# A new issue order on all six queues, and TensorE's unread products of the opening removed

### What does this kernel compute?

```python
x = x + tanh(g_xattn) * xattn(layernorm(x), ctx, Wq, Wkv, Wout)   # causal softmax over 256 keys, 16 heads of 32
# feed-forward on layernorm(x): every row of x, of the weights and of h quantised by its largest magnitude
gate_up = einsum('bsh,oh->bso', xq, w1q)                          # 2 * 1408 columns
h = silu(gate) * up
x = x + tanh(g_ffn) * einsum('bsi,oi->bso', quantise(h), w2q)
```

### What does the change do?

Steps of all queues are put in another order, in opening, slot and ending; the steps themselves, their buffers and their semaphores are as before. Two parts stand out. `spare` is deleted with its ten calls, 31 matmuls of 512 columns; the five inside `score_pair` and the twenty in the closing stay. On ScalarE all exponentials of the last batch now come ahead of the first `silu`, where five silus stood among them before. On TensorE in the ending the last batch's score pairs each come later among the `gate_up` steps, and in the opening six `scores` follow one another. The core of the diff, first ScalarE's slot and ending, then TensorE's opening, slot and ending:

```diff
                 def slot(b):
+                    norm2(b - 2, 0)
                     exps(b, 0)
                     copy_v(b + 1, 1)
-                    exps(b, 1)
-                    norm2(b - 2, 0)
                     norm2(b - 2, 1)
                     high_q(b + 2, 0)
+                    exps(b, 1)
                     high_o(b - 1, 0)
+                    norm1(b + 3, 0)
+                    exps(b, 2)
+                    high_q(b + 2, 1)
+                    exps(b, 3)
+                    norm1(b + 3, 1)
                     high_o(b - 1, 1)
-                    high_q(b + 2, 1)
-                    exps(b, 2)
-                    exps(b, 3)
...
                     exps(B - 1, 0)
                     exps(B - 1, 1)
-                    exps(B - 1, 2)
                     norm2(B - 3, 0)
                     norm2(B - 3, 1)
+                    exps(B - 1, 2)
+                    exps(B - 1, 3)
                     high_o(B - 2, 0)
-                    exps(B - 1, 3)
+                    high_o(B - 2, 1)
+                    exps(B - 1, 4)
+                    exps(B - 1, 5)
+                    exps(B - 1, 6)
+                    copy_u(B - 1, 0)
+                    exps(B - 1, 7)
                     silu(0, 0)
                     silu(0, 1)
-                    exps(B - 1, 4)
                     silu(0, 2)
-                    high_o(B - 2, 1)
-                    exps(B - 1, 5)
-                    exps(B - 1, 6)
-                    exps(B - 1, 7)
+                    copy_u(B - 1, 1)
                     silu(1, 0)
                     silu(1, 1)
-                    copy_u(B - 1, 0)
-                    copy_u(B - 1, 1)
                     silu(1, 2)
...
 
-                def spare(bank, n):
-
-                    if bank == 2:
-                        pe.wait_ge(s["k_copied"], 1)
-                    for i in range(n):
-                        pe.matmul(psum[:, bank, :], wkv_hi[:, 0:P], wkv_hi[:, 0:H], start=True, stop=True)
-
                 def opening():
                     transposed(0, 0)
+                    pe.wait_ge(s["t_copied"], 1)
+                    transposed(0, 1)
                     keys(0, 0)
+                    keys(0, 1)
                     values(0, 0)
                     values(0, 1)
-                    pe.wait_ge(s["t_copied"], 1)
-                    transposed(0, 1)
-                    keys(0, 1)
                     queries(0, 0)
                     queries(0, 1)
                     pe.wait_ge(s["t_copied"], 2)
@@ -1765,27 +1758,22 @@
                     queries(0, 3)
                     pe.wait_ge(s["q_lo"], 2)
                     transposed(1, 0)
-                    spare(0, 3)
-                    spare(0, 3)
                     pe.wait_ge(s["t_copied"], 3)
                     transposed(1, 1)
-                    spare(0, 9)
                     scores(0, 0)
                     scores(0, 1)
+                    scores(0, 2)
+                    scores(0, 3)
+                    scores(0, 4)
+                    scores(0, 5)
                     pe.wait_ge(s["q_lo"], 1)
                     queries(1, 0)
-                    scores(0, 2)
-                    scores(0, 3)
                     queries(1, 1)
-                    scores(0, 4)
-                    scores(0, 5)
                     pe.wait_ge(s["t_copied"], 4)
                     queries(1, 2)
+                    queries(1, 3)
...
-                    score_pair(b, 7)
                     scores(b + 1, 14)
                     scores(b + 1, 15)
+                    score_pair(b, 7)
                     output(b - 1, 1, 0)
+                    maxima_rows(b + 1)
                     output(b - 1, 1, 1)
-                    maxima_rows(b + 1)
                     weigh(b, 2)
...
-                    output(B - 3, 1, 1)
                     pe.wait_ge(s["max_done"], 2 * NHEAD * (B - 1) + 30)
                     maxima_rows(B - 1)
-                    weigh(B - 2, 2)
-                    weigh(B - 2, 3)
-                    score_pair(B - 1, 0)
+                    output(B - 3, 1, 1)
                     pe.wait_ge(s["u_copied"], 2 * (B - 1))
                     gate_up(0, 0, 0, 4)
                     pe.wait_ge(s["mt_copied"], B - 1 + 1)
                     gate_up(0, 0, 1, 0)
+                    pe.wait_ge(s["max_done"], 2 * NHEAD * (B - 1) + 32)
+                    broadcast(B - 2, 0)
                     pe.wait_ge(s["x1_done"], 2 * (B - 3) + 2)
                     gate_up(0, 1, 0, 6)
-                    score_pair(B - 1, 1)
+                    score_pair(B - 1, 0)
                     pe.wait_ge(s["x1_done"], 2 * (B - 3) + 1)
                     gate_up(0, 1, 1, 7)
-                    pe.wait_ge(s["max_done"], 2 * NHEAD * (B - 1) + 32)
-                    broadcast(B - 2, 0)
+                    pe.wait_ge(f["a_done"], 1)
+                    gate_up(0, 2, 0, 4)
                     pe.wait_ge(f["c_done"], 1)
                     broadcast(B - 2, 1)
-                    score_pair(B - 1, 2)
-                    pe.wait_ge(f["a_done"], 1)
-                    gate_up(0, 2, 0, 4)
+                    score_pair(B - 1, 1)
                     pe.wait_ge(s["on_done"], 2 * (B - 2) + 1)
                     gate_up(0, 2, 1, 1)
```

More of the change, by code:

```diff
@@ L430, in opening @@
                     load_weights(2)
+                    spread_q_hi(2, 0)
+                    spread_q_hi(2, 1)
+                    move_weights(1)
                     spread_q_lo(2, 0)
                     spread_q_lo(2, 1)
-                    spread_q_hi(2, 0)
-                    spread_q_hi(2, 1)
+                    spread_q_hi(2, 2)
+                    load_context(3)
+                    spread_q_hi(2, 3)
+                    load_rows(4)
                     spread_q_lo(2, 2)
-                    load_context(3)
                     spread_q_lo(2, 3)
                     spread_k_hi(2, 0)
[L439 to L442, removed]
                     spread_k_lo(2, 0)
@@ L487, in ending @@
                     load_x(2)
+                    store_xq(B - 4)
+                    load_x(3)
                     load_x1(0)
+                    load_x1(1)
+                    load_x(4)
+                    load_x1(2)
                     load_residual(B - 2)
                     load_w2()
-                    load_x(3)
-                    load_x(4)
+                    store_x1(B - 2)
+                    load_x(5)
+                    load_x(6)
                     store_xq(B - 3)
+                    load_residual(B - 1)
                     turn(0)
[L495 to L498, removed]
                     turn(1)
                     turn(2)
-                    load_x(6)
+                    store_xq(B - 2)
                     store_x1(B - 1)
+                    turn(3)
                     load_x(7)
-                    store_xq(B - 2)
-                    turn(3)
-                    load_x1(2)
+                    store_out(0)
                     turn(4)
-                    store_out(0)
                     store_out(1)
@@ L762, in ending @@
                     quantise(B - 3, 0)
+                    product(0, 0)
+                    product(0, 1)
+                    product(0, 2)
                     product(1, 0)
@@ L979, in opening @@
                     copy_t(1, 0)
+                    weights(0)
                     high_t(1, 1)
                     copy_t(1, 1)
+                    copy_v(0, 0)
+                    copy_v(0, 1)
                     high_q(1, 0)
@@ L1393, in slot @@
                     measure(b - 1, 1)
+                    weigh_rows(b + 2)
+                    if b + 2 == PIECES - 1:
+                        dve.tensor_scalar(w_scale[:, W1T:NW], w_scale[:, W1T:NW], gates[:, 1:2], None,
+                                          ALU.mult).then_inc(s["gate_step"], 1)
                     reciprocals(b)
@@ L1414, in ending @@
                     step(B - 4, 0)
+                    step(B - 4, 1)
                     maxima(B - 1, 12)
@@ L1417, in ending @@
                     maxima(B - 1, 14)
+                    residual(B - 3, 0)
                     maxima(B - 1, 15)
                     negate(B - 1)
-                    step(B - 4, 1)
-                    residual(B - 3, 0)
+                    measure(B - 3, 0)
+                    reciprocals(B - 2)
+                    split_reciprocals(B - 2)
                     residual(B - 3, 1)
-                    measure(B - 3, 0)
                     measure(B - 3, 1)
-                    reciprocals(B - 2)
+                    normalise(B - 2, 0)
                     gate_part(0, 0, 4)
-                    split_reciprocals(B - 2)
                     up_part(0, 0, 0)
                     gate_part(0, 1, 6)
-                    normalise(B - 2, 0)
                     up_part(0, 1, 7)
+                    up_part(0, 2, 1)
+                    gate_part(0, 2, 4)
                     normalise(B - 2, 1)
```

(111 more changed lines are left out.)

263 lines of the change are left out of this document (120 added, 143 removed).

### What does the profiler show before the change?

The page is one execution under the profiler, slowest core; times in us unless marked ns, Lnnn a source line. Parts: engine busy times, 40 slices in busy tenths (PEclk is TensorE's granted clock), DMA queues, the critical chain, the costliest instruction groups (busy, mean ns, idle before and its releaser), DMA issues. The chain is left out here.

```text
span 741.8 us, 17019 instructions
## 1 busy us (share of the span) xinstructions
PE 705.6 (95%) x5376; PEld 514.4 (69%) x5401; DVE 628.7 (85%) x1900; ACT 416.5 (56%) x630; POOL 575.9 (78%) x763
## 2 busy tenths in 40 slices
PE   3999899999999999999999999879999999999996
PEld 3877788888888879889889886546544444444442
DVE  5386988898898898898898887669999999999994
ACT  5466558558567667667677555285444343443431
POOL 5459578788897797887887876576898888888884
PEclk9999999999999999999999999999999999999999
DMA  8787978778867878868877769853466565656657
GB/s 244 182 221 192 261 188 215 228 183 223 229 180 215 234 166 231 225 178 234 229 181 224 183 167 240 199 122 98 111 154 136 144 150 132 159 130 146 154 123 206
DMA packets 137983, 137.59 MB, mean 185 GB/s; under 512 B 90381, under 2 KB 99879, under 8 KB 137767
## 3 DMA queue, kind: packets, MB, share of 16 engines
q1 hardware_dynamic: 136832, 135.97, 71.6%
q10 hardware_dynamic: 1063, 0.54, 0.4%
HBM read 40.24 MB, written 25.31 MB: 88 GB/s over the span
## 5 line engine op out<-in xcount | busy, mean ns | idle before, releaser
L1222 DVE CUSTOM_DVE_ANT_0 junk<-psum,mask 128x128 f32<-128x128 f32 (+1 forms) x512 | 155.3, 354 | 43.4 <-PE psum L1621 40.1
L2075 PE MATMUL psum<-w1q,xqb 128*128 128x512 bf16 (+1 forms) x753 | 157.0, 361 | 2.1 <-DMA xqb<-xq_scratch 1.2
L924 ACT ACTIVATE prob<-psum 128x768 f32<-128x768 f32 x128 | 104.3, 815 | 74.8 <-PE psum L1714 73.4
L798 POOL TENSOR_TENSOR hidden<-hidden 128x512 f32<-128x512 f32 (+1 forms) x94 | 110.0, 1185 | 29.7 <-ACT hidden L1134 29.6
L2075 PEld LDWEIGHTS psum<-w1q,xqb 128*128 128x128 bf16 x768 | 74.3, 98 | 80.1 <-issue 2.4
L615 POOL TENSOR_SCALAR_AFFINE_SELECT prob<-prob 128x512 f32<-128x512 f32 x128 | 90.5, 712 | 36.6 <-ACT prob L924 35.7
L1139 ACT ACTIVATE hidden<-hidden,round_bias,hinv 128x1408 f32<-128x1408 f32 x31 | 48.4, 1561 | 107.6 <-DVE hinv L1539 107.6
L623 POOL TENSOR_TENSOR prob<-prob 128x256 f32<-128x256 f32 x128 | 94.1, 741 | 6.7
L2085 PE MATMUL psum<-w2q,hqT 128*128 128x512 bf16 x332 | 76.9, 379 | 0.5
L1668 PE MATMUL psum<-xT_hi,wq_hi 128*128 128x256 f32 x256 | 74.3, 290 | 2.1 <-POOL xT_lo L630 2.0
L1621 PE MATMUL psum<-heads 96*128 96x256 f32 x256 | 76.1, 333 | 0.0
(11 more groups left out here) (132 smaller groups left out, 1813.3 us busy)
## 6 DMA issues: line engine op xcount, KB each, us to landing
heads<-k_hi SPq DMA_DIRECT2D x128, 128.0 KB, 2.4
heads<-q_hi SPq DMA_DIRECT2D x128, 128.0 KB, 2.6
xln<-x_dram SPq DMA_DIRECT2D x16, 512.0 KB, 4.6
heads<-k_lo SPq DMA_DIRECT2D x64, 128.0 KB, 3.8
heads<-q_lo SPq DMA_DIRECT2D x64, 128.0 KB, 2.4
x<-x_dram SPq DMA_DIRECT2D x16, 512.0 KB, 3.7
x_scratch<-x SPq DMA_DIRECT2D x16, 512.0 KB, 4.2
x1b<-x_scratch SPq DMA_DIRECT2D x32, 256.0 KB, 3.4
```

Source lines behind the costliest of these rows:

```text
L798: pool.tensor_tensor(up[t % 3][:, o], gate[t % 3][:, o], up[t % 3][:, o], ALU.mult).then_inc(f["prod_done"], 1)
L924: act.activation(prob[:, g % 2, pair % 2, 0:CAUSAL // P].rearrange("p k h q -> p h k q"), psum[:, 2:4, 0:CAUSAL].rearrange("p h (k q) -> p ...
L1222: dve.tensor_tensor_reduce(junk[:, n % 2, 0:w], psum[:, h % 2, cols], m, 1.0, LOWEST, ALU.add, ALU.max, mx[:, X % 2, t, h:h + 1]).then_inc ...
L2075: last = pe.matmul(psum[:, bank, 0:w], xqb[:, t % 4, k, :], w1q[:, k, half * I + o:half * I + o + w], start=(k == 0), stop=(k == KH - 1))
```

### How long did it take before?

| | |
|---|---|
| time, median of 3 runs | 744.97 us (743.43 to 745.52) |
| profiled execution | 743.56 us, its span 741.8 us |
| busy share: TensorE, VectorE, GpSimd, ScalarE | 95%, 85%, 78%, 56% |
| mean granted TensorE clock | 0.998 of full speed |

### Faster or slower?

Faster: a run takes 0.83% less time than it did.

The kernel takes 738.92 us (738.06 to 739.67), the kernel before 745.25 us in the same comparison: a ratio of 0.9917, 95% interval 0.9898 to 0.9935, 6.3 us less. The profiled execution after took 739.67 us, its span is 737.9 us.

A forecast was written before the change was run, and what follows sets the result against it. The prediction took TensorE to bound the kernel through most of the span, with gains possible only at opening and ending. From 744.97 us it took 4.5 us for the ending and added 1.5 us for the opening: 742.0 us, between 736.5 and 747.5.

The forecast's parts named there:

- the three terms of the sum: Whole kernel: ending 4.5 us less, opening 1.5 us more, nothing from the new order of the slot.
- The ending, forecast 4.5 us less: Last batch's attention among the first feed-forward tiles: fewer table loads and a partly filled wait give 4 to 5 us.
- four loads that go: Ending, ScalarE: four of five table loads go, 5.1 us; with shorter TensorE waits and stalls counted as 3.5 us.
- one wait for moved rows: Ending: last batch's first score pair waited 2.44 us; three gate_up steps ahead of it fill about 1.5 us.
- The middle, forecast as nothing: Attention slots: TensorE busy for 99.97 of 100 us, same matmuls after; nothing expected, the new order can only open waits.
- the unlikely other side: Thirteen slots each open a 0.4 us wait, opening loses 4 us at half clock: about 749 us; slower by over 0.3%: 0.21.
- The opening, forecast 1.5 us worse: Opening: 31 unread products go, some 7 us of queue, but little comes back; low clock and waits make it 1.5 us worse.
- The lower clock: Opening: without the unread products TensorE's clock, already 0.95, stays low for longer; part of the 1.5 us worse.

### Why was the prediction right on the whole and wrong in its steps?

The forecast was 742.0 us, between 736.5 and 747.5; measured were 738.92 us, 6.3 us less than before. The kernel got faster, as forecast, and inside the range, but the three terms of the sum were all off. That the total came near is in part luck: ending and opening gave more than said, and the middle, put at nothing, took part of it back.

**The main cause** is the ending, in which the last batch's attention runs among the first feed-forward tiles: its new order alone makes the kernel 7.0 us faster (736.68 for 743.68 us). Within it, the last batch's exponentials ahead of every silu are needed for all of the gain: with only the first tile's three silus put back among the exponentials, and all the rest as changed, the kernel took 746.97 us where the one before took 744.22 us, so it was no longer faster. Each change between exponential and silu costs ScalarE a table load of 1.28 us, and TensorE's next score pair waits for the exponential behind two loads. With the silus put back TensorE was idle for 4.16 us from 480 to 500 us and its clock there fell to 0.83; the changed kernel has neither. From the copy of the last maxima rows to the last exponential it took 28.19 us before, 19.55 us after, and 26.98 us with the silus put back. The four loads are 5.1 us of these last 7.4 us and the silus' own time is 1.7 us; which of the two weighs more for the kernel was not tried.

The Trainium skill, "ScalarE: Activation LUTs", section "What ACT_TABLE_LOAD costs", has about 1283 ns for a load; the trace's 1.28 us agrees. The same section of the Trainium skill adds about 1380 ns of drain to each switch; here the trace differs, as an exponential starts 1.29 to 1.30 us after the start of its load (488.31 after 487.02 us, 492.79 after 491.49 us) and a load 0.02 us after the end of the work before it (491.49 after 490.86 + 0.61 us). The measurement decides.

**The ending, forecast 4.5 us less.** The mechanism was right in part, the size was not: 7.0 us. The forecast counted four loads that go, priced at 3.5 us, and one wait for moved rows that is partly filled, priced at 1.5 us. What failed is the price of the first: the loads' going was taken for the gain, but it brings none by itself. With the silus and their products alone moved behind the exponentials, the kernel took 744.67 us, 1.0 us more than before: the exponentials ended 4.1 us sooner, but VectorE stood still for 8.24 us at the first hidden tile's maximum, which needs those silus, and TensorE waited 3.33 us for an eviction behind it and 2.44 us for a copy on ScalarE. With these two steps moved as well, the kernel took 742.96 us, 1.5 us less than before and not clear of no change. With every queue's new ending but ScalarE's, it took 746.75 us, 2.3 us more than before. So ScalarE's order and the order of the others are worth nothing, or little, alone, and 7 us together. Together they also take away waits that the forecast did not count: the kernel before has 10.6 us of TensorE's waits from 440 to 560 us, of which the forecast looked at the 6.2 us for exponentials and moved rows, and the changed kernel has 2.2 us. That TensorE's own new steps, with `gate_up` (the feed-forward's first product) ahead of the score pairs, account for what is missing in the run with the two steps moved is only argued: TensorE's order without its partners', or theirs without TensorE's, was not tried.

**The middle, forecast as nothing.** This step failed. TensorE was busy for 99.97 of 100 us before, so a new order had nothing to win there. The prediction said that it could only open waits, and yet put the term at nothing. The new slot alone made the kernel 6.8 us slower (750.49 for 743.68 us). The period of a slot grew from 28.4 to 28.77 us in every trace with the new slot. All of this lies where the transpose of the maxima waits for VectorE, a wait which an output product used to fill: the same fourteen matmuls take 3.54 us there for 3.11 us. The prediction named just this, a wait of 0.4 us in each slot, but as the unlikely other side. The change carries the loss: with the old slot put back the changed kernel took 736.06 us, 2.9 us less than the changed kernel's median in another call. Why the slot costs 6.8 us alone and less than half of that among the other parts stays open.

**The opening, forecast 1.5 us worse.** Its new order alone, without the 31 unread products, made the kernel 1.5 us faster (742.23 for 743.68 us, interval of the ratio 0.9960 to 0.9999), so the sign was wrong. The lower clock came as said: it fell to 0.50 of full, 1.2 GHz, from 27 to about 36.7 us, where 24 matmuls stood 0.21 us apart instead of 0.12 us, and the first scores waited for maxima (0.43 and 0.27 us). The 4.1 us by which these scores came sooner were gone at the first row copy (49.42 us for 48.74 us in the kernel before). What was missed is the slot that follows, from the second row copy to the third: 29.12 us for 31.08 us with the new opening alone, with TensorE idle for 0.22 us of it instead of 2.48 us. One wait that went is 1.00 us for a copy of values that used to stand last in ScalarE's opening.

The forecast of 3 us less came out as 6.3 us less: the ending gave 2.5 us more and the opening 3 us more than said, and the slot took part of it back.

### What carries over to other kernels?

Count what stands between two functions of ScalarE that need different tables when another engine waits for the second: here three silus put back, 1.7 us of work with four loads of 1.28 us, cost the changed kernel 6.0 us between the profiled executions and some 8 us by the medians. A step moved on one in-order queue is worth what the other queues let through: look in each of them for the next step that needs the moved one (here a maximum on VectorE), and move it along, or the gain turns into a wait there. On a saturated stretch give every step that waits for another engine, such as a transpose for fresh data, something independent ahead of it: 0.36 us in a slot, eleven times, is 4 us.

### What did the runs show of the hardware?

Executions of one kernel differ by up to 10 us, and the granted clock of TensorE goes with that only loosely. Of the 13 executions of the kernel before that were compared with the silus put back, those at a mean clock of 0.998 and 0.999 took 740.88 and 740.54 us, the four at 0.983 to 0.989 between 749.11 and 750.33 us. But of the 25 that were compared with the single stages, one at 0.987 took 742.93 us and one at 0.993 took 743.41 us. So a mean clock doesn't price an execution, and whether a low clock made it long or the waits of a long one made the clock low is not shown. One place of the fall is where the ending begins; the windows of the kernel with the new opening alone:

```profile
444.00:448.00 4.00, 2.92 (x51) 1.64 (x43) 3.86 (x7) 1.22 (x4) 2.44 (x6) 1.00 0.73 190
448.00:452.00 4.00, 3.39 (x15) 2.93 (x16) 1.51 (x3) 2.54 (x5) 1.37 (x2) 0.65 0.70 223
452.00:456.00 4.00, 4.00 (x19) 3.67 (x17) 2.40 (x16) 1.34 (x3) 2.22 (x4) 0.50 0.82 302
```

Around the fall TensorE was idle for 1.08 us of one window and 0.61 us of the next. In the profiled execution of the kernel before it was idle for 0.22 and 1.36 us of the same two windows and the clock was 1.00 through this stretch, so these amounts of idle time alone don't tell whether it falls. One profile of a kernel like this says little of a difference of 3 us; medians of many executions say more.
